# A decoder layer on eight cores: the calls of all five engines in a new order

## What was changed

The list of calls of each of the five engines is laid out anew, from the first weight piece to the end; the same calls are made, with the same tiles. The first loads, fills and splits, before written out ahead of the lists, become calls in them (`first_in`, `value_bias_in`, `constants_in`, `side_in`, `query_bias`, `fills`), with their waits inside. The core of the diff, by engine (SyncE, TensorE, ScalarE, VectorE, GpSimd):

```diff
-            sp.dma_start(first_sb[:, :], first).then_inc(x_loaded, 16)
-            for i in range(3):
-                piece(i)
-            sp.dma_start(vb_sb[:, :], v_b).then_inc(vb_loaded, 16)
-            for i in range(3, 8):
-                piece(i)
-            sp.dma_start(consts_sb[:, :], consts).then_inc(consts_loaded, 16)
-            context_in(0)
-            for i in range(8, 12):
-                piece(i)
-            sp.dma_start(side_sb[:, :], side).then_inc(side_loaded, 16)
-            for i in range(12, len(RAW)):
-                piece(i)
-            mask_in(0)
-            sp.dma_start(x_res[:, :, :], x[0]).then_inc(xr_loaded, 16)
-            x_parts_in(1)
+            def first_in():
+                sp.dma_start(first_sb[:, :], first).then_inc(x_loaded, 16)
+
+            def value_bias_in():
+                sp.dma_start(vb_sb[:, :], v_b).then_inc(vb_loaded, 16)
+
+            def constants_in():
+                sp.dma_start(consts_sb[:, :], consts).then_inc(consts_loaded, 16)
+
+            def side_in():
+                sp.dma_start(side_sb[:, :], side).then_inc(side_loaded, 16)
...
-            mask_in(1); piece(15); piece(16); piece(17); piece(18); piece(19); piece(20); piece(21); piece(22)
-            x_parts_in(2); piece(23); mask_in(2); context_in(1); keys_stacked(0); residual_in(1); x_parts_in(3)
...
+            piece(0); first_in(); piece(1); piece(2); piece(6); piece(3); value_bias_in(); piece(4); piece(5)
+            piece(7); piece(11); piece(13); piece(8); context_in(0); piece(10); piece(9); piece(15); piece(14)
+            piece(18); piece(12); x_parts_in(1); residual_in(0); piece(19); constants_in(); x_parts_in(2); piece(21)
+            piece(16); mask_in(1); piece(17); side_in(); mask_in(0); keys_stacked(0); context_in(1); mask_in(2)
+            piece(23); queries_stacked(0, 0); piece(20); piece(22); x_parts_in(3); queries_stacked(0, 1)
+            residual_in(1); residual_in(2); context_in(2); queries_stacked(1, 0); queries_stacked(1, 1)
+            keys_stacked(1); context_in(3); residual_in(3); keys_stacked(2); queries_stacked(2, 0); mask_in(3)
+            queries_stacked(2, 1); keys_stacked(3); queries_stacked(3, 0); queries_stacked(3, 1); result_out(0)
+            result_out(2); result_out(1); result_out(3)
...
-                if "QK" in last_use:
-                    pe.wait_ge(*last_use["QK"])
+                pe.wait_ge(consts_set, 1)
...
-            qk_proj(0); qk_proj(1); v_proj(0); scores_self(0); qk_proj(2); qk_proj(3); v_proj(1); qk_proj(4)
-            context_self(0); scores_self(1); qk_proj(5); v_proj(2); attn_out(0); qk_proj(6); scores_self(2)
-            context_self(1); qk_proj(7); v_proj(3); attn_out(1); values_and_times(0); scores_self(3); context_self(2)
...
-            ffn_up(3); weights_T(19); scores_x(22); scores_x(23)
-            weights_T(20); weighted_values(8); weighted_values(9); x1_transposed(3); heads_out(2, 0); queries(3)
-            weights_T(21); ffn_down(3); weights_T(22); weighted_values(10)
-            ffn_up(4); ffn_up(5); ffn_up(6)
-            scores_x(24); weights_T(23); scores_x(25); ffn_down(4); ffn_down(5); weighted_values(11); weights_T(24)
...
-            ffn_down(10); x2_transposed(3); ffn_down(11); ffn_up(12)
-            ffn_up(13); ffn_up(14); ffn_up(15); ffn_down(12); ffn_down(13); ffn_down(14); ffn_down(15)
+            keep_warm(10); qk_proj(0); qk_proj(1); v_proj(0); scores_self(0); qk_proj(2); qk_proj(3); v_proj(1)
+            qk_proj(4); scores_self(1); context_self(0); v_proj(2); qk_proj(5); qk_proj(6); scores_self(2); qk_proj(7)
+            v_proj(3); context_self(1); values_and_times(0); attn_out(0); scores_self(3); v_proj(4); context_self(2)
...
+            weights_T(19); scores_x(21); ffn_up(3); scores_x(22); weighted_values(8); weighted_values(9); scores_x(23)
+            ffn_up(4); x1_transposed(3); weights_T(20); ffn_down(2); queries(3); weights_T(21); ffn_up(5); ffn_down(3)
+            ffn_up(6); weights_T(22); ffn_up(7); weights_T(23); scores_x(24); scores_x(25); heads_out(2, 0)
...
+            ffn_down(8); ffn_down(9); ffn_down(10); x2_transposed(3); ffn_down(11); ffn_up(12); ffn_up(13); ffn_up(14)
+            ffn_up(15); ffn_down(12); ffn_down(13); ffn_down(14); ffn_down(15)
...
+                if i == 0:
+                    act.wait_ge(qb_set, 1)
...
-            relu(12); hidden_part(12); relu(13); hidden_part(13); relu(14); relu(15); rsqrt_guess(2, 2)
-            hidden_part(14); hidden_part(15); rsqrt_guess(3, 2)
...
+            def query_bias():
+                act.wait_ge(x_loaded, 16)
+                act.mul(qb_scaled[:, :], qkb_sb[:, 0, :], float(HD) ** -0.5).then_inc(qb_set, 1)
...
+            rsqrt_guess(3, 1); rsqrt_guess(1, 2); hidden_part(11); x2_part(3); relu(12); relu(13); hidden_part(12)
+            hidden_part(13); relu(14); relu(15); hidden_part(14); hidden_part(15); rsqrt_guess(2, 2)
+            x2_times_steps(3); rsqrt_guess(3, 2)
...
-            v_copy(0); weight_lo(3); weight_lo(4); maxima_self(0); weight_lo(5); weight_lo(6); weight_lo(7); v_copy(1)
-            sums_self(0); weight_lo(8); weight_lo(9); weight_lo(10); weight_lo(11); context_rest(0); maxima_self(1)
-            weight_lo(12); weight_lo(13); v_copy(2); sums_self(1); mask_bias(0); mask_bias(1); weight_lo(14)
-            maxima_self(2); context_rest(1); v_copy(3); sums_self(2); weight_lo(15); weight_lo(16); weight_lo(17)
...
-            square(3); sums_x(22); maxima_x(23); queries_rest(3); spikes(0); square(4); sums_x(23); residual_spikes(0)
-            square(5); norm_result(0); maxima_x(24); maxima_x(25); square(6); sums_x(24); sums_x(25); maxima_x(26)
-            residual_x(2); sums_x(26); maxima_x(27); norm_x(2); square(7); sums_x(27); maxima_x(28); x2_rest(2)
-            maxima_x(29); sums_x(28); sums_x(29); square(8); maxima_x(30); square(9); maxima_x(31); sums_x(30)
-            square(10); sums_x(31); spikes(1); square(11); residual_spikes(1); residual_x(3); norm_x(3)
-            norm_result(1); x2_rest(3); spikes(2); square(12); square(13); residual_spikes(2); square(14); norm_result(2)
-            square(15); spikes(3); residual_spikes(3); norm_result(3)
+            weight_lo(0); x_rest_first(); weight_lo(1); weight_lo(2); v_copy(0); weight_lo(3); weight_lo(4)
+            maxima_self(0); weight_lo(5); weight_lo(6); weight_lo(7); v_copy(1); sums_self(0); weight_lo(8)
+            weight_lo(9); weight_lo(10); maxima_self(1); v_copy(2); weight_lo(11); weight_lo(12); sums_self(1)
+            weight_lo(13); maxima_self(2); context_rest(0); v_copy(3); sums_self(2); weight_lo(14); weight_lo(15)
+            context_rest(1); maxima_self(3); v_copy(4); context_rest(2); sums_self(3); keys_rest(0); context_rest(3)
+            maxima_self(4); v_copy(5); residual_self(0); sums_self(4); norm_self(0); maxima_self(5); weight_lo(16)
+            weight_lo(17); weight_lo(18); v_copy(6); context_rest(4); sums_self(5); maxima_self(6); mask_bias(0)
...
+            maxima_x(22); square(4); maxima_x(23); queries_rest(3); sums_x(22); square(5); sums_x(23); spikes(0)
+            maxima_x(24); maxima_x(25); square(6); sums_x(24); residual_spikes(0); square(7); sums_x(25); maxima_x(26)
+            residual_x(2); sums_x(26); maxima_x(27); norm_x(2); sums_x(27); maxima_x(28); x2_rest(2); maxima_x(29)
+            sums_x(28); sums_x(29); maxima_x(30); square(8); maxima_x(31); norm_result(0); sums_x(30); sums_x(31)
+            spikes(1); square(9); square(10); residual_spikes(1); square(11); residual_x(3); norm_x(3); x2_rest(3)
+            spikes(2); square(12); square(13); square(14); square(15); norm_result(1); residual_spikes(2)
+            norm_result(2); spikes(3); residual_spikes(3); norm_result(3)
...
+            def x_rest(g):
+                pool.wait_ge(xh_ready, g + 1)
...
-            deltas(0); deltas(1); values_normed(0); values_normed(1); residual_bias(0); values_normed(2)
...
+            fills(); values_normed(0); values_normed(1); deltas(0); residual_bias(0); x_rest(1); values_normed(2)
+            values_normed(3); values_normed(4); values_normed(5); values_normed(6); deltas(1); x_rest(2)
```

More of the change, by code:

```diff
@@ L591, in _ @@
[L591 to L605, removed]
@@ new lines, in _ @@
+            queries(0); attn_out(5); context_self(6); scores_self(7); qk_proj(16); qk_proj(17); values_and_times(1)
+            attn_out(6); scores_x(0); scores_x(1); v_proj(8); scores_self(8); context_self(7); v_proj(9); attn_out(7)
+            weights_T(0); qk_proj(18); scores_x(2); qk_proj(19); v_proj(10); weights_T(1); x1_transposed(1)
+            scores_x(3); qk_proj(20); scores_self(9); weights_T(2); context_self(8); queries(1); qk_proj(21)
+            attn_out(8); scores_x(4); weights_T(3); scores_x(5); qk_proj(22); weighted_values(0); weighted_values(1)
@@ new lines, in _ @@
+            scores_self(10); weights_T(4); context_self(9); v_proj(11); weights_T(5); heads_out(0, 0); keys(1)
```

(98 more changed lines are left out.)

96 lines of the change are left out of this document (13 added, 83 removed).

## The computation

```python
# self-attention, 16 heads of 64
q, k, v = (einsum('bsd,hpd->bhsp', x, w) + b for w, b in ...)
attn = softmax(einsum('bhqp,bhkp->bhqk', q, k) / sqrt(64), axis=2)      # over the queries
x = layernorm(x + einsum('bhqk,bhkp->bqhp', attn, v).reshape(B, S, -1) @ l_w.T + l_b)
# cross-attention to ctx, 16 query heads of 16, 4 key/value heads
ct = cumsum(session_deltas); bias = tbw * log1p(abs(ct[:, :, None] - ct[:, None, :]))
w = softmax(q2 @ k2.T / 4 + bias + (1 - mask) * -1e9, axis=-1)
x = layernorm(x + (w @ v2) @ Wo)
# feed-forward with spikes, 5 steps
h = square(relu(x @ W_fc.T)); y = h @ W_proj.T
for step in range(5): mem = 0.9 * mem + y - (mem > 1); spikes += mem > 1
x = layernorm(x + spikes / 5)
```

## Where the time went without the edit

| | |
|---|---|
| time, median of 3 runs | 272.64 us (272.15 to 272.66) |
| span of the profiled execution, slowest core | 270.9 us (cores: 268.8 to 270.9) |
| PE busy | 246.0 us, 91% |
| ACT busy | 204.2 us, 75% |
| DVE busy | 170.6 us, 63% |
| POOL busy | 87.7 us, 32% |
| granted TensorE clock, mean of the core | 0.991 |
| chain that ended last, by engine | PE 47%, DVE 21%, ACT 13%, DMA 6%, issue 5%, SyncE's queue 5% |

### Profiler output for the unedited kernel

The page is one execution under the profiler, slowest core; times in us unless marked ns, Lnnn a source line. Parts: engine busy times, 40 slices in busy tenths (PEclk is TensorE's granted clock), DMA queues, the critical chain, the costliest instruction groups (busy, mean ns, idle before and its releaser), DMA issues.

```text
span 270.9 us, 6360 instructions; the slowest of 8 cores (268.8 to 270.9 us)
## 1 busy us (share of the span) xinstructions
PE 246.0 (91%) x2164; PEld 221.6 (82%) x2164; DVE 170.6 (63%) x565; ACT 204.2 (75%) x762; POOL 87.7 (32%) x86
## 2 busy tenths in 40 slices
PE   8989988999999999999999999999797898988940
PEld 8879877899999989989888989878776787868940
DVE  1568358864235764453596644358879876999955
ACT  3798598767757888988799698879996699952600
POOL 7040331013302342353024535212442456522420
PEclk9999999999999999999999999999999999999996
DMA  7999943240042010034411002430034300001011
GB/s 164 299 320 181 219 145 87 77 96 25 2 116 47 13 42 0 2 82 99 97 33 47 2 1 57 102 80 1 0 76 102 99 1 0 4 0 41 0 39 39
DMA packets 11407, 19.23 MB, mean 71 GB/s; under 512 B 2288, under 2 KB 2800, under 8 KB 11376
## 3 DMA queue, kind: packets, MB, share of 16 engines
q1 hardware_dynamic: 11376, 18.83, 26.5%
HBM read 11.48 MB, written 1.05 MB: 46 GB/s over the span
## 4 chain that ended last, share of the span: by engine, by line
PE 47%; DVE 21%; ACT 13%; DMA 6%; issue 5%; SPq 5%; POOL 1%; POOLq 0%; DVEq 0%; ACTq 0%
PE bank_qk L343 11%; PE bank_y L348 8%; DMA mask_sb<-in_mask 6%; ACT p_sb L721 6%; PE bank_pt L343 5%; DVE x L972 4%; PE bank_scores L425 4%; PE bank_hc L436 3%; SPq L268 3%; ACT e_sb L667 3%; PE bank_qk L495 3%; PE bank_pt L519 3%; DVE p_sb L926 2%; DVE bn L825 2%; DVE x L846 2%
## 5 line engine op out<-in xcount | busy, mean ns | idle before, releaser
L721 ACT ACTIVATE p_sb<-p_sb,negmax 128x128 f32<-128x128 f32 x128 | 49.7, 393 | 5.5 <-DVE negmax L926 5.4
L1049 POOL TENSOR_TENSOR p_sb<-p_sb,rsum 128x512 f32<-128x512 f32 x32 | 33.9, 1058 | 54.9 <-DVE rsum L933 54.9
L667 ACT ACTIVATE e_sb<-bank_scores,negmax 128x128 f32<-128x128 f32 x128 | 45.0, 381 | 6.5 <-DVE negmax L863 6.5
L1026 POOL TENSOR_TENSOR vn<-v_sb,rsum 128x512 f32<-128x512 f32 x16 | 16.7, 1045 | 73.8 <-DVE rsum L869 73.8
L926 DVE CUSTOM_DVE_ANT_0 p_sb<-bank_scores,tbias 128x128 f32<-128x128 f32 x128 | 29.0, 286 | 15.2 <-PE bank_scores L510 8.1
L667 ACT ACTIVATION_READ_ACCUMULATOR e_sb<-bank_scores,negmax 128x1 f32 x128 | 28.2, 220 | 0.0
L1057 POOL TENSOR_TENSOR h_lo<-h_sb,h_hi 128x512 fp32r<-128x512 f32 x16 | 20.6, 1288 | 22.6 <-ACT h_hi L757 12.4
L721 ACT ACTIVATION_READ_ACCUMULATOR p_sb<-p_sb,negmax 128x1 f32 x128 | 24.4, 191 | 0.0
L863 DVE TENSOR_REDUCE negmax<-bank_scores 128x8 f32<-128x1024 f32 x16 | 19.4, 1216 | 2.1 <-PE bank_scores L425 2.1
L348 PE MATMUL bank_y<-lw_hi,ctx_lo 128*128 128x256 f32 x64 | 19.0, 297 | 1.9 <-DVE ctx_lo L884 1.9
L425 PE MATMUL bank_scores<-q_sb,k_sb 64*128 64x128 f32 x256 | 18.6, 285 | 1.2 <-ACT k_sb L658 1.0
(11 more groups left out here) (199 smaller groups left out, 753.1 us busy)
## 6 DMA issues: line engine op xcount, KB each, us to landing
k_stack<-kz_hi SPq DMA_DIRECT2D x32, 64.0 KB, 2.0
q_stack<-q_hi SPq DMA_DIRECT2D x32, 64.0 KB, 2.0
x<-in_weights SPq DMA_DIRECT2D x6, 256.0 KB, 11.2
pT<-in_weights SPq DMA_DIRECT2D x5, 256.0 KB, 5.9
r_sb<-in_weights SPq DMA_DIRECT2D x5, 256.0 KB, 9.5
c_raw<-in_cT SPq DMA_DIRECT2D x4, 256.0 KB, 2.7
h_sb<-in_weights SPq DMA_DIRECT2D x4, 256.0 KB, 11.0
x_res<-in_x SPq DMA_DIRECT2D x4, 256.0 KB, 3.3
```

The costliest lines, as they stand in the source:

```text
L667: last = act.activation(e_sb[:, s, hh, b, :], SS[:, hh, s * T + b * P:s * T + (b + 1) * P], ACT.Exp, bias=negmax1[:, hh, s, b:b + 1], accu ...
L721: last = act.activation(p_sb[:, j % 2, h, :], p_sb[:, j % 2, h, :], ACT.Exp, scale=-1.0, bias=negmax2[:, j % 2, h:h + 1], accum_out=sums2[ ...
L1026: pool.tensor_tensor(vn[:, :, :].rearrange("p b (h d) -> p b h d", d=HD), v_sb[:, d % 2, :, :].rearrange("p b (h d) -> p b h d", d=HD), rs ...
L1049: pool.tensor_tensor(p_sb[:, j % 2, :, :], p_sb[:, j % 2, :, :], rsum2[:, j % 2, :].unsqueeze(2).to_broadcast([P, REP, P]), ALU.mult)\
```

## Timing with the edit

The edit saved 2.3% of the run time.

The kernel takes 266.77 us (266.33 to 267.43), against 272.64 us before: ratio 0.9774, 95% interval 0.9751 to 0.9797, so 2.3% or about 6 us less. The profiled execution spans 265.1 us on its slowest core (the cores: 262.0 to 265.1), at clocks of 0.982 to 0.989; the instructions are the same 6360.

The account below looks back on a forecast made before the run. TensorE was taken to bound the middle, with gains only where it idles and in the tail: 1.5 + 1.2 + 0.6 = 3.3 us, so 272.64 - 3.3 = 269.3 us, range 265.8 to 272.4 us.

Parts of the forecast that it names:

- TensorE bounds the middle: Most stretches between 44 and 180 us: TensorE is busy all 20.00 us, which reordering the same matmuls cannot shorten.
- VectorE's wait of 3.52 us for the second mask: Early on: it delays unit 2's maxima, ScalarE then waits 2.37 us; the new order removes the wait.
- 1.5 us to be won at the start: TensorE's 3.07 us idle between 28 and 44 us: 1.5 us counted, as later loads can cost some back.
- A late transfer: New load queue: piece 12, constants or side weights stall TensorE some 3 us, giving 274 us; slower had chance 0.14.
- 1.2 us between 200 and 220 us: Of 3.12 us TensorE idle, 1.2 us won by moving the first result's normalisation behind the last cross-attention maxima.
- the chain: From 203 to 217 us it runs through VectorE, with two small normalisation steps of 0.93 and 1.22 us.
- 0.6 us in the tail: Tail: two normalisations moved behind the last square fill the last spikes' wait of 3.19 us, winning 0.6 us.
- The last square does come forward: Tail: pushing the last square (ends 258.6) forward was to help TensorE by under 1 us.

## Review

### Why the prediction was right, and where its sum was short

It was 269.3 us with a range of 265.8 to 272.4; measured were 266.77 us against 272.64. The side and the range were right, the gain of 3.3 us was little more than half of the 5.9 us measured (6.2 us by the ratio). Below, "at equal work" compares the times at which TensorE has started the same amount of matmul work, mean of the cores; the difference is the new order's lead.

**The main cause.** The new order takes idle time from TensorE, the busiest engine, and most of it late. With the new order up to 190 us alone and the old one after it, the kernel took 271.14 us (ratio 0.9932); with the new order up to 207 us 269.46 us (0.9839); with all of it 266.77 us (0.9774). So the start up to 190 us brings 1.9 us, the 17 us after that 2.5 us (good to 1.4 us), and the rest 1.8 us (good to 1.5 us). Two parts of the late gain were shown by undoing them in the new order: three feed-forward products in a row on one PSUM bank, the second and third of them each waiting 0.69 us for ScalarE to empty it, cost 1.2 us (good to 0.7 us; 268.44 us), and the statistics and normalisation of the first group's result ahead of the maxima of cross-attention unit 24, the first unit of the last group, cost 2.5 us (good to 1.4 us; 269.78 us), as much as all that is won behind that unit. The rest of what is won between 190 and 207 us was not taken apart by a run. The traces show one path in it: the transfers for the last group start within 0.08 us of the end of unit 23's scores, take SyncE 11.1 to 11.2 us to issue and some 2 us to land, and only then can unit 24 start. Before, the scores of unit 23 waited 0.99 us for the maxima of an earlier unit and started at 196.33 us, unit 24's at 210.96 us; after, they start at 193.29 and 207.11 us. When the scores of unit 24 alone were put ahead of one feed-forward product, they stood 2.04 us and started no earlier (210.71 us, against 210.70 us with them behind it).

**TensorE bounds the middle, so nothing is won between 44 and 180 us: nearly right.** At equal work the lead is 1.3 us at 56 us, 1.0 us at 138 us and 2.5 us at 190 us. Worked out in the same way it is 2.0 us at 152 us and 0.9 us at 180 us, so it comes and goes in the middle, and what stays is won between 180 and 190 us, a stretch that the prediction left out; no run took it apart.

**VectorE's wait of 3.52 us for the second mask, and 1.5 us to be won at the start: right in the wait and near in the sum, as a larger gain and a loss offset each other.** The lead at 56 us is 1.3 us. The mechanism was tested alone: with only the two mask calls on VectorE put off, in the old order, the kernel took 270.41 us, 2.4 us less, with a lead of 2.2 us at 56 us. The new order of the loads gives some of it back: TensorE waits 1.50 us at 23.3 us, behind ScalarE, which waits for piece 9 (value weights), and 0.71 us at 45.3 us for the side weights; with the masks alone put off and the old order of the loads it is busy without a break from 20 to 28 us and from 44 to 50 us. No run changed the loads alone. After, on ScalarE and TensorE:

```profile
20.86 0.62 ACT L621 CAST wv_hi<-r_sb 128x512 fp32r<-128x512 f32 x1 [1.35 <-DMA r_sb<-in_weights]
...
23.31 0.51 PE L355 MATMUL bank_qk<-wv_hi,x_hi 128*128 128x256 f32 x2 [1.50 <-ACT k_sb L647]
...
45.29 1.13 PE L471 MATMUL bank_qk<-c_raw,side_sb 128*128 128x256 f32 x4 [0.71 <-DMA side_sb<-in_side]
```

A late transfer was named as the way to a slower kernel: piece 12, the constants or the side weights. The side weights did come late, and the larger wait was for piece 9, which was not named; together they took 2.2 us of TensorE's time, not enough to turn the sign.

**1.2 us between 200 and 220 us, from the normalisation of the first result: the step that was mis-sized.** The mechanism was right, for putting that block back costs 2.5 us, but the term was too small for two reasons, apart from the chain, which was said to run through VectorE until 217 us and goes on through ScalarE and GpSimd from 214 us. It looked at one window, whose 3.12 us of idle time it took for all there was, and passed over 190 to 200 us, where TensorE was busy for 8.45 of 10 us. And it read the three products in a row, which make 1.38 us of the idle time, as belonging to VectorE's chain. At equal work the stretch from 190 to 210 us gave 3.3 us and the next, to 225 us, 0.6 us: 3.9 us where 1.2 us was counted.

**0.6 us in the tail: wrong in sign.** On the slowest cores the last transposes before the feed-forward come 6.09 us earlier (246.21 to 240.12 us), the last spikes 5.77 us earlier (261.80 to 256.03 us): 0.3 us is lost, not 0.6 us won. The last square does come forward, and TensorE's last matmul starts 6.9 us earlier (261.48 to 254.58 us), 0.8 us of which is made in the tail, as foreseen. TensorE before, and after:

```profile
246.21 0.66 PE L482 MATMUL bank_pv<-consts_sb,x 128*128 128x128 f32 x4 [0.54 <-DVE x L846]
...
261.48 0.28 PE L348 MATMUL bank_scores<-wpj_hi,h_hi 128*128 128x256 f32 x1
```

```profile
240.12 0.66 PE L477 MATMUL bank_pv<-consts_sb,x 128*128 128x128 f32 x4 [0.57 <-DVE x L831]
...
254.58 0.28 PE L344 MATMUL bank_scores<-wpj_hi,h_hi 128*128 128x256 f32 x1
```

But the two normalisations that moved behind the square didn't fit into the wait that they were to fill. VectorE's timeline after:

```profile
249.20 0.69 DVE L942 SCALAR_TENSOR_TENSOR h_sb<-bank_pv,r_sb 128x512 f32<-128x512 f32 x1 [0.56 <-POOL h_lo L1037]
...
250.39 2.86 DVE L831 TENSOR_SCALAR x<-x,mv,rstd 128x256 f32<-128x256 f32 x2
253.17 0.74 DVE L810 BATCH_NORM_STATS2 bn<-x 128x6 f32<-128x256 f32 x2
...
255.38 0.74 DVE L831 TENSOR_SCALAR x<-x,mv,rstd 128x256 f32<-128x256 f32 x2
256.03 3.59 DVE L957 SCALAR_TENSOR_TENSOR x<-bank_scores,x 128x512 f32<-128x512 f32 x5
```

The first took 2.86 us where the second took 0.74 us, and the last spikes started with no wait for TensorE, whose last matmul had started at 254.58 us. No run moved these two calls alone, so that they cost the 0.6 us is read from the trace and not tested.

**What stays open.** The halves are not additive: the old order up to 190 us and the new one after it took 272.98 us, as long as the old order throughout. Part of that is a seam, at which VectorE waited 2.23 us for a call that the other list has later, and the scores of unit 23 started 2.8 us later than before; how much the late order would bring behind the old start, with no seam, was not tried.

### What to carry to other kernels

Within a list, look for a call that waits for something far from its first use, with others behind it that the busiest engine needs: moving two such calls gave 2.4 us, where the whole new order gave about 6 us. Then look for calls of the busiest engine in a row that share one buffer, and put ready work between them. Move a call only together with those that feed it on the other engines: a feed-forward product moved forward on TensorE alone made this kernel 2.6 us slower, and the scores moved forward alone took back a gain of 1.1 us. And look for the call that starts a long row of transfers, as the scores of unit 23 did here: the next group can't start before that row has landed, however its own calls are placed.

### What the runs showed of the hardware

VectorE and GpSimd can hold each other up. The normalisation of a 128 x 256 float32 tile on VectorE takes 0.41 us in the median, and 1.51 us at the most on the slowest core after. The two slow ones of the tail start at 250.39 us, to the hundredth when GpSimd starts its two subtractions, and they end at 253.25 us, 0.15 us after them. GpSimd's timeline after:

```profile
246.56 2.54 POOL L1037 TENSOR_TENSOR h_lo<-h_sb,h_hi 128x512 fp32r<-128x512 f32 x2 [6.96 <-ACT h_hi L746]
250.39 2.71 POOL L1037 TENSOR_TENSOR h_lo<-h_sb,h_hi 128x512 fp32r<-128x512 f32 x2 [1.29 <-ACT h_hi L746]
```

VectorE's 2.86 us there are 2.12 us more than the 0.74 us of the same pair of instructions at 255.38 us, when GpSimd is idle; GpSimd's own two take 2.71 us beside it and 2.54 us at 246.56 us. Before, such a pair took 1.70 us at 256.31 us, beside one subtraction.

The same holds for small steps. In the normalisation of the first group's result before, two steps of two columns last until an instruction of GpSimd ends (211.05 and 212.28 us). VectorE and GpSimd before:

```profile
210.06 0.99 DVE L837 TENSOR_TENSOR nt<-rs 128x2 f32<-128x2 f32 x1
211.09 1.21 DVE L839 SCALAR_TENSOR_TENSOR nu<-nt,ve 128x2 f32<-128x2 f32 x1
```

```profile
209.49 1.56 POOL L1049 TENSOR_TENSOR p_sb<-p_sb,rsum 128x512 f32<-128x512 f32 x1
211.00 1.28 POOL L1057 TENSOR_TENSOR h_lo<-h_sb,h_hi 128x512 fp32r<-128x512 f32 x1
```

With GpSimd idle these steps take 0.15 and 0.16 us, so some 1.9 us of that block's time before was a wait for GpSimd. It goes the other way too: GpSimd's 1.56 us at 209.49 us, begun 0.03 us after one of VectorE's squares (209.46 us), is 1.04 us in its like at 204.04 us after. Not every instruction of VectorE is held up: the five spike steps, which read a PSUM bank and an SBUF tile, take 3.58 us from 203.88 us after, with GpSimd busy nearly throughout, and 3.59 us from 256.03 us, with GpSimd idle.

The Trainium skill, in "GPSIMD Engine Reference", section "Specifications", says that GpSimd's SBUF interfaces are shared with VectorE, with contention for VectorE's instructions in a 2-port mode or with two SBUF inputs. The trace agrees for two SBUF inputs, with the small steps above (0.99 against 0.15 us). The normalisation of a tile has one large SBUF input, and no trace shows its mode; that it is held up is shown by the 2.86 us. In the tail VectorE bears nearly all of it: an instruction that was moved to fill a wait met the other engine's work there and lasted almost four times as long.
